# Another succession of the pieces of each step, on all five engines, in a fused state-space and mixture-of-experts kernel

**Trace summary.** How to read it: one execution, slowest core, us unless ns; L and a number is a source line. 1 busy time by engine, 2 the same in 40 slices (tenths; PEclk the granted TensorE clock), 3 DMA queues, 4 the chain that set the end, 5 groups by cost and what they waited for, 6 DMA issues and landing times.

```text
span 1240.5 us, 25656 instructions
## 1 busy us (share of the span) xinstructions
PE 1120.5 (90%) x8213; PEld 955.2 (77%) x8213; DVE 1113.4 (90%) x1852; ACT 896.8 (72%) x1508; POOL 892.0 (72%) x1177
## 2 busy tenths in 40 slices
PE   7878887899989999999989999999989999899982
PEld 4556666678887878788787988788887988789882
DVE  1999999999999999999999999999999999898432
ACT  3785858477888878687787878778787878785320
POOL 3656475865678895888868895888868885885644
PEclk9899999999999999999999999999999999899997
DMA  6433332356655556466665567556755556768883
GB/s 187 127 108 88 82 85 82 112 157 197 213 164 173 169 186 221 132 182 210 212 180 165 169 182 213 158 173 196 225 175 166 177 180 203 228 209 252 294 274 91
DMA packets 159894, 217.13 MB, mean 175 GB/s; under 512 B 15376, under 2 KB 90000, under 8 KB 159760
## 3 DMA queue, kind: packets, MB, share of 16 engines
q1 hardware_dynamic: 146672, 196.26, 51.5%
q0 software_dynamic: 8192, 16.79, 4.4%
q10 hardware_dynamic: 4896, 2.43, 0.7%
HBM read 186.26 MB, written 29.16 MB: 174 GB/s over the span
## 4 chain that ended last, share of the span: by engine, by line
PE 37%; DVE 21%; issue 16%; POOL 13%; ACT 9%; DMA 3%; POOLq 0%; SPq 0%; DVEq 0%; ACTq 0%
DVE p_db L1481 11%; PE p_y L1242 6%; DVE h L1492 6%; PE p_db L1226 6%; PE p_misc L1251 4%; POOL xs_dram L950 4%; PE p_gu L1402 3%; PE p_gu L1393 3%; ACT dA L1043 3%; POOL ysel L964 3%; PE p_gu L1414 2%; POOL dBT L916 2%; PE p_misc L1306 1%; PE p_misc L1262 1%; PE p_misc L1332 1%
## 5 line engine op out<-in xcount | busy, mean ns | idle before, releaser
L1481 DVE TENSOR_TENSOR_SCAN p_db<-dA,p_db 128x512 f32<-128x512 f32 x512 | 609.6, 1213 | 32.6 <-PE p_db L1226 24.2
L1043 ACT ACTIVATE dA<-dt_sb,A_sb 128x510 f32<-128x510 f32 x512 | 332.0, 711 | 19.8 <-DVE p_db L1481 18.7
L1492 DVE TENSOR_TENSOR h<-p_db,c_wide 128x512 f32<-128x512 f32 x512 | 335.3, 676 | 2.5 <-DMA c_wide<-rows_dram 0.9
L916 POOL TENSOR_SCALAR dBT<-wT,bcT 128x256 f32<-128x256 f32 x512 | 245.4, 479 | 86.3 <-PE p_db L1226 18.4
L1226 PE MATMUL p_db<-ident,dBT 128*128 128x128 f32 x1536 | 229.8, 279 | 51.6 <-DVE h L1492 38.4
L1242 PE MATMUL p_y<-ident,h 128*128 128x128 f32 x2048 | 264.9, 274 | 0.4 <-DVE h L1492 0.4
L1226 PEld LDWEIGHTS p_db<-ident,dBT 128*128 128x128 f32 x1536 | 179.2, 143 | 106.7 <-issue 77.6
L1242 PEld LDWEIGHTS p_y<-ident,h 128*128 128x128 f32 x2048 | 233.8, 142 | 13.3 <-issue 10.0
L950 POOL DMA_INDIRECT xs_dram<-xn,slot x128 | 126.6, 989 | 99.9 <-issue 44.6
L905 POOL TENSOR_TENSOR dBT<-w_sb,b_wide 128x1024 f32<-128x1024 f32 x64 | 151.5, 2367 | 26.8 <-ACT dA L1043 10.5
L964 POOL DMA_INDIRECT ysel<-ys_dram,slot x128 | 123.6, 965 | 53.7 <-issue 33.8
(11 more groups left out here) (211 smaller groups left out, 1588.9 us busy)
## 6 DMA issues: line engine op xcount, KB each, us to landing
c_wide<-rows_dram SPq DMA_DIRECT2D x256, 256.0 KB, 4.0
wring<-w_moe_dram SPq DMA_DIRECT2D x169, 384.0 KB, 4.3
b_wide<-rows_dram SPq DMA_DIRECT2D x64, 256.0 KB, 4.7
xt<-xs_dram SPq DMA_DIRECT2D x41, 256.0 KB, 4.3
ys_dram<-yo SPq DMA_DIRECT2D x34, 256.0 KB
dA<-w_moe_dram SPq DMA_DIRECT2D x12, 384.0 KB, 5.5
x_sb<-x_dram SPq DMA_DIRECT2D x16, 256.0 KB, 4.2
out_dram<-x SPq DMA_DIRECT2D x15, 256.0 KB, 5.4
```

Of the source, the lines that this page charges most:

```text
L916: op = pool.tensor_scalar(dBT[:, j % DBT_RING, c], wT[:, g % 2, c], bcT[:, g % 2, 0, c, n:n + 1], STATE_EPS, ALU.mult, ALU.add)
L1043: act.activation(dst[:, :, 1:], src[:, :, 1:], ACT.Exp, scale=A_sb[:, half, n:n + 1]).then_inc(exp_done, 1)
L1481: dve.tensor_tensor_scan(input_bank(j, half)[:], dA[:, j % DA_RING, half], input_bank(j, half)[:], 0.0, ALU.mult, ALU.add).then_inc(scan_d ...
L1492: dve.tensor_tensor(h[:, j % H_RING, half], input_bank(j, half)[:], c_wide[:, j % C_RING], ALU.mult).then_inc(times_c, 1)
```

**Starting point.**

- median of 3 runs: 1241.95 us (1241.25 to 1246.44)
- profiled execution: 1242.85 us, span 1240.5 us
- PE busy: 1120.5 us (90%)
- DVE busy: 1113.4 us (90%)
- ACT busy: 896.8 us (72%)
- POOL busy: 892.0 us (72%)
- scans on DVE: 512, 609.6 us busy
- multiplications by C on DVE: 512, 335.3 us busy

**Computes.**

```python
def mixer(x):                                  # x = layernorm(input)
    xc, z = split(x @ in_proj_w.T)             # 2 x 256 channels
    u = causal_conv4(xc) + conv_b              # full 256x256 filter, 4 taps
    dt = clip(sigmoid(u @ dt_w.T + dt_b), 1e-4, 1)
    A, Bm, Cm = -exp(A_log), u @ B_w.T, u @ C_w.T
    for t in range(256):                       # 16 states for each of 256 channels
        dA = exp(clip(dt[t] * A, -5, 5))
        state = dA * state + dt[t] * Bm[t] * u[t] + 1e-6
        y[t] = sum(state * Cm[t], states) + D * u[t]
    return (y * silu(z)) @ out_w.T

def ffn(x):                                    # x = layernorm(input + mixer)
    shared = (silu(x @ sg.T) * (x @ su.T)) @ sd.T
    p, which = top_2_of_8(sigmoid(x @ router_w.T + routing_bias))
    weights = p / sum(p)
    return shared + sum(weights * expert[which](x))
```

**Patch.** The strings of all five engines are replaced, for every phase. Each string has the same names, each as many times as before; only their succession is another. The functions that the names call, their waits, the buffers, the banks and the plan of slots stay. Below are four of the changed places: an even step of 4 to 12 on PE and on DVE, step 16 on DVE (behind the last scan's group), and step -1 on POOL. In step -1 only the pieces for group 0 do anything: the last two `d` are the inputs of units 0 and 1, and the last `c` is the clamp of unit 0.

```diff
 PE_ORDER = (
...
-    ("U i0 N U X h G i1 N X yb0 G G h yb1 i0 G N i1 i0 xnT h u0 X i1 v0 U U op G i0 N N X h i1 U u1 i1 X",
-     "i0 v1 i0 h i1 xn2T G i0 X U U i0 logit h dt0 f0 i1 G h dt1 f1 N i0 N h N i1 X U h i0 G i1 X X G N",
-     "bc U i1 h z0 U i0 G G G i1 N X z1 i0 N cT i0 i1 U X i1 X U rank N h N U U wT0 h U N G h X X h wT1",
-     "X N i0 i1 G G i0 h i1 U i0 i1 N X G h",),
...
+    ("N h G i0 N X U i1 yb0 G X G G h N yb1 i0 U U G i1 i0 xnT h u0 i1 v0 U op i0 N X h X U N i1 X u1 i1",
+     "i0 v1 i0 G xn2T i1 h logit i0 h i1 U i1 N N i0 dt0 f0 X N h h G U dt1 X i0 G i0 U f1 h G i1 X i1 U",
+     "N bc X i0 z0 G N h i1 X U z1 i0 N G cT U i1 X X U i1 rank G h X U N N N h i0 U wT0 h G X X wT1 N U",
+     "i0 N i1 G i0 h h G i1 X G U i0 h i1",),
...
 )
 DVE_ORDER = (
...
-    ("Q s0 P stats1 s1 t0 s0 t1 C Q s1 Q yd0 t0 t1 C yd1 C P s0 C s1 t0 s0 C P t1 C s1 t0 P t1 P x1 C s0",
-     "C t0 stats2 s1 s0 t1 t0 C P Q Q s1 P Q t1 s0 s1 lg s0 t0 t1 t0 r s1 Q Q s0 t1 t0 s1 s0 Q r P r C r",
-     "Q C P r t1 s1 t0 Q r t1 r s0 r P Q P s1 r t0 s0 t1 t0 Q C r Q s1 r r t1 r s0 r s1 r P C Q r P C r",
-     "r r r r r r P r r r t0 t1 P s0 s1 t0 s0 r t1 s1 t0 s0 s1 C t1 Q r t0 C r t1 P",),
...
+    ("P s0 Q stats1 Q t0 Q s1 s0 P t1 s1 yd0 t0 C t1 P yd1 s0 t0 s1 s0 Q t1 s1 C t0 C P C P t1 x1 s0",
+     "stats2 t0 s1 s0 P t1 s1 Q t0 s0 t1 s1 lg Q C t0 Q t1 s0 s1 r Q t0 t1 P r s0 s1 C r t0 C r s0 P r",
+     "t1 P r C Q C t0 s1 r P s0 Q t1 r t0 r Q C r C s1 s0 Q t1 C C s1 Q C r P t0 r s0 r s1 r t1 r P Q r",
+     "P C r Q r Q r r P r r r r r r t0 t1 r s0 r t0 s1 r t1 s0 s1 P t0 t1 s0 s1 t0 P C t1",),
...
-    ("yd0 C yd1 P x1 stats2 P P lg P r r r r C r r r r r r r P r r Q C C r r Q r C r r C r r r Q r s0 s1",
-     "r r r Q C r Q r r P Q P r P Q C C P P Q Q Q C C Q P P Q C P C C Q P P C Q C Q P Q",),
...
+    ("C s1 yd0 yd1 P P x1 stats2 P lg C Q P r C r r r C r r r r r C Q r r r r C s0 r r r Q r r r Q C r r",
+     "P r r r r r Q Q P r Q Q Q r Q r P C P P Q P C C C P C Q Q P C Q P C Q C Q P P C P",),
...
 )
 POOL_ORDER = (
-    ("S clip0 d c c d S c S S c d c S c c c S c d d d S d d c S c w0 d d d S S S d clip1 w1 d S c d c d",
-     "c d S S S S c c",),
...
+    ("S clip0 S c S c c S d S S d d S c c S c d c d S w0 c c clip1 c S S c d d d d c S S d S d c d S c",
+     "w1 d c d d S c d",),
...
 )
```

**Forecast.** The prediction took DVE to bound the long middle, with PE close behind. From 1242 us, minus 1.5 at the start, plus 2.5 and minus 1 at the end, with 0 for the middle, gave 1242 us, between 1228 and 1256.

**Effect.** About level: a run takes 0.26% more time than it did.

The changed kernel takes 1247.48 us (median of 17 runs, 1244.75 to 1250.51), the kernel before on the same chips 1244.01 us. The ratio is 1.0026 (95% interval 1.0017 to 1.0035): slower by some 3 us. The profiled execution has a span of 1245.3 us, 4.8 us over the one before.

The account below looks back on a forecast made before the run.

Parts of the forecast that it names:

- the outcome that was given the best chance: Whole kernel: time within 0.5% of the kernel before, chance 0.42, against 0.29 each for faster and slower.
- a loss of 1.5: End: plus 2.5 us from the pushed last pair of products, minus 1 us from routing pieces waiting for fewer products.
- The succession takes no instruction away, so the middle gives 0 us: Steady middle steps: only DVE's idle time, some 28 us, could come back; under 0.3 us a step either way, sum 0.
- One more microsecond a step, behind a late piece of PE: Steady steps, strongest slower case: one microsecond lost each (11 us), plus the end's full 5 us, giving 1258 us.
- The clamp of unit 0 goes ahead, minus 1.5 us: Start, on POOL: unit 0 clamped before unit 1's inputs, first scan up to 2 us earlier, counted as minus 1.5 us.
- The POOL pieces that the forecast took for the ones ahead of the first scan: Start: four pieces of 0.48 us making unit 1's inputs, said to stand just ahead of the chain's first transposes.
- The products behind the additions push the end by 2.5 us: End, step 16: products now behind a gather-waiting addition push the last pair by up to 5 us; counted plus 2.5.

**Why the prediction held, and which of its steps did not.**

The forecast was 1242 us, within 0.5% of the kernel before, with 1228 to 1256 us as the range. Measured was 1247.48 us, 0.26% slower: inside the range, and within 0.5%, the outcome that was given the best chance. The forecast of no change rested on terms of which the largest was wrong. That it held is in part luck: in the traces the middle lost 10.2 us where nothing was expected, the start gave 3.1 us where 1.5 was, and the end and the two steps ahead of it gave 2.3 us where a loss of 1.5 was expected.

**The main cause.** The succession puts small routing instructions of DVE, with two SBUF inputs, beside long instructions of POOL, and DVE then waits until POOL's ends. In steps 6, 8, 10 and 12 one comparison of 128x64 took 2.07 to 2.09 us where it takes 0.20 to 0.30 away from POOL's multiplication. In step 8 that multiplication, of 2.36 us, had begun 0.35 us ahead of it. With that one piece moved, and all else of the change in place, the kernel took 1236.73 us: 10.8 us less than the changed kernel, and 0.66% (0.44 to 0.89%) less than the kernel before. The change would have been a gain but for this one place. The same piece moved into POOL's multiplication in the old kernel made that 0.63% (0.41 to 0.85%) slower.

**"The succession takes no instruction away, so the middle gives 0 us."** This is the step that failed. Steps 3 to 13 took 779.4 us where they had taken 769.2; the new strings in those steps alone made the kernel 0.64% (0.45 to 0.83%) slower, some 8 us. The forecast took DVE's busy time as fixed, as the instructions stay, and looked for gains and losses in its idle time alone. DVE's idle time in these steps hardly moved, 22.2 us before and 22.9 after. But busy time holds waits as well. The instructions that lasted to the end of POOL's are shown as busy, with no wait ahead of them, and DVE's busy time rose by 9.4 us in these steps and by 11.4 us over the run. Of the 9.4 us the one comparison makes 7.2 (four times some 1.8 us), a second small product of two SBUF tensors 2.5 (0.83 in place of 0.20 us, four times); others change by less, some of them back. The forecast compared scans and multiplications in the strings, and not the small pieces against what POOL does at that time. The trace before had the hint: `nm<-mv`, of 4 elements, had a mean of 349 ns where `rs<-mv`, of the same size, had 162.

**"One more microsecond a step, behind a late piece of PE"**, given as the strongest way to the slower side, had the size right (steps 3 to 13 lost 10.2 us) and the mechanism wrong: of the 10.2 us, 9.4 are added busy time of DVE. PE's part came behind it (below). That case added up to 1258 us, above the range's own end of 1256.

**"The clamp of unit 0 goes ahead, minus 1.5 us."** The clamp of unit 0 was passed 1.8 us sooner, at 30.9 us in place of 32.7, and the first scan did not wait for it in either kernel: it waits for PE, which does four matmuls of the gates (two pairs of 1.71 us) ahead of the first transposes. The scan began 0.53 us sooner, at 33.11 us, and the 0.5 us are there already in a POOL product at 26 us. They are no gain that can be told from scatter: two more traces with the old strings at the start have their first scan at 33.11 and 33.82 us. So this term was worth nothing that the runs show. The POOL pieces that the forecast took for the ones ahead of the first scan ran at 34.5 us, behind its start at 33.64. The start as a whole gained more: with the new strings of steps -1 to 2 alone the kernel was 0.27% (0.09 to 0.45%) faster, 3.4 us. In the traces DVE's busy time in steps 0 to 2 fell by 2.7 us at the same 275 instructions. In step 2 what small pieces last beyond their usual time shrank from 2.6 to 0.3 us, most of it one `nm<-mv` of 1.93 us that had ended with POOL's multiplication. That is the main cause again, with the other sign, as two traces show it; it was not tried by itself.

**"The products behind the additions push the end by 2.5 us."** They stand there, and the end did not get longer: from the start of the last scan on it took 101.2 us against 103.1. One pair of products began 4.0 us later, counted from the last scan, but the last products ended 0.4 us sooner, at 1223.4 us, well ahead of the last gathers at 1230.07, which wait for the addition ahead of them to free their buffer. What made the end 1.9 us shorter stays open.

**Which instructions wait.** An extra comparison of two SBUF tensors beside POOL's multiplication took 1.46 to 1.80 us, to POOL's end, and the kernel 1245.49 us; a reduction of one tensor in the same place took 0.21 us, and the kernel 1235.47 us. The multiplications by C, with one input in PSUM and one in SBUF, kept 0.67 to 0.69 us beside the same POOL instruction, so the second SBUF input made the difference, and not that an operation has two operands. The Trainium skill, in "SBUF — State Buffer", section "Who interferes with whom", states that "A DVE instruction with two SBUF inputs contends with a GpSimd instruction that reads SBUF", and that an instruction with at most one SBUF input, outside the two-port modes, does not; the later of the two blocks fully. For the comparison, the reduction and the multiplications by C the runs agree. Two rows ask for care. `nm<-mv`, a TENSOR_SCALAR with one SBUF input, took 1.93 us to POOL's end; whether it ran in such a mode no run here shows. And a comparison of two SBUF tensors in step 15 that began 0.28 us ahead of POOL's multiplication, while POOL still issued a gather, lasted to the multiplication's end all the same: 2.70 us.

**What to carry to other kernels.**

Where an order of work is changed, compare the mean duration of each group before and after, small ones too: a group whose mean grows with its shape unchanged may be waiting inside its busy time, and here no list of waits named it. On an engine that sets the time, keep small DVE instructions that read two SBUF tensors away from long POOL instructions; one piece set ahead of two multiplications was worth nearly 1% of the run here. A single SBUF input is not always enough, as `nm<-mv` shows, so read the durations. A step that is repeated multiplies such a meeting, so look at one steady step of both engines side by side before counting on the idle time.

**What was not expected of the hardware.**

In some kernels the stall on DVE was followed by a fall of TensorE's clock. In the changed kernel PE has a gap behind the stall, and in steps 6 and 8 and at the start of 7 and 13 its granted clock fell to 0.5 (1.2 GHz) for 3.4 us, where the kernel before kept 1.00 from 260 to 1071 us. Windows of the changed kernel, in step 6 and in step 10:

```profile
463.66:470.66 7.00, 6.19 (x48) 5.25 (x46) 7.00 (x13) 5.30 (x10) 4.03 (x7) 0.99 0.28 92
470.66:474.66 4.00, 3.84 (x15) 2.83 (x16) 3.97 (x7) 3.17 (x5) 3.92 (x3) 0.58 0.00 0
...
752.14:759.14 7.00, 6.21 (x49) 5.37 (x47) 7.00 (x13) 5.41 (x10) 3.91 (x7) 1.00 0.61 193
759.14:763.14 4.00, 3.82 (x28) 3.16 (x28) 3.97 (x7) 3.17 (x5) 3.92 (x3) 1.00 0.01 4
```

With the comparison moved early, step 6:

```profile
467.05:474.05 7.00, 7.00 (x56) 5.85 (x54) 6.97 (x13) 6.66 (x14) 5.28 (x8) 1.00 0.29 95
474.05:478.05 4.00, 4.00 (x31) 3.47 (x31) 3.82 (x6) 2.35 (x3) 2.76 (x2) 1.00 0.00 0
```

PE was busy 6.2 of 7 us ahead of the fall, and 7.0 of 7 where nothing fell. But step 10 had the same gap and kept its clock, so here the gap was followed by a fall in one step and by none in another. The odd steps with a fall at their start (7 and 13) are 1.2 to 2.2 us longer than 9 and 11; that is what a fall seems to cost there. Step 6 with its fall is 1.2 us longer than step 10, but it is 1.1 us longer in the kernel with the early comparison too, where neither step has a fall, so the fall in step 6 shows no price. With the comparison moved early no fall is left in steps 4 to 13, and the odd steps take 269.1 us in place of 273.0. With the extra comparison two falls came back, in steps 8 and 12.

Most of the 10.8 us is the stall itself. From step 6 to step 13 the kernel with the early comparison is 13.5 us shorter than the changed one (and 1.9 us longer in steps 3 to 5). Of the 13.5 us, 10.1 are DVE's busy time (556.9 against 546.8 us), and 3.4 its idle time, all of it in steps 7 and 13, at whose start the clock had fallen. So some 3 us is an estimate, from these two traces, of what the clock took. And the old kernel with its comparison moved into POOL's multiplication lost 7 us with the clock at 1.00 from 260 to 1078 us: the stall needs no fall to cost time.
